# Four runs of identity multiplies on TensorE between the last output projection and the first expert

### What does this kernel compute?

```python
x = x + _L0_xattn_ref(_layernorm(x, axis=-1), ctx_2048, mask_BxS2_bk0)
x = x + _L0_attn_ref(_layernorm(x, axis=-1), w_q, w_k, w_v, w_o)
x = x + _L0_ffn_ref(_layernorm(x, axis=-1), gate_w, Wg, Wu, Wd, cWg, cWu, cWd)

# _L0_ffn_ref
logits = x2d @ gate_w.T
rw, scores = softmax(logits), sigmoid(logits)
_, sel = top_k(scores, 4)
w = take_along_axis(rw, sel, axis=-1); w = w / w.sum(axis=-1, keepdims=True)
large = _moe(x, Wg, Wu, Wd, cw_large)      # 32 experts, inner width 192
small = _moe(x, cWg, cWu, cWd, cw_small)   # 16 experts, one for each pair, inner width 128
return large + 0.05 * small
```

### What does the change do?

A helper `warm(n)` multiplies the 128x128 float32 identity by itself n times into PSUM bank 2, which nothing reads afterwards before it is written again. It is called four times: 28 multiplies behind the ranks of the last tile but one, 24 behind the last logits, 22 behind a new wait for the list of expert 2, and 24 behind the turned rows of expert 0. The wait for the list is the only new one.

```diff
+            def warm(n):
+
+                for _ in range(n):
+                    nc.tensor.matmul(xb[:, 0:P], ident[:, :], ident[:, :], start=True, stop=True)
+
             tiles(pe, step)
             end = Tile(T // 2 - 1, 1)
             ranks(end.ahead(-1))
+            warm(28)
             fill(T - 1, "xn3T", "tail", turn(xn3[:, end.par, :]), (sig["ln3_done"], T + CREDIT))
             logits(T - 1, end, "tail")
+            warm(24)
             ranks(end)
@@
             pe.wait_ge(counted, 1)
+            pe.wait_ge(idx_loaded[2], DMA)
+            warm(22)
             turn_rows(Expert(0, 0))
+            warm(24)
 
             def step(x):
                 if x.ahead(1) is not None:
                     turn_rows(x.ahead(1))
                 gate_up(x)
```

### What does the profiler show before the change?

One profiled execution on the slowest core, in us unless ns is written; L12 is line 12 of the kernel. 1 busy time (PEld: TensorE's weight loads), 2 busy tenths in 40 slices (PEclk: granted clock), 3 DMA queues, 4 the chain that ended last, 5 costly groups with the idle time before them and its releaser, 6 DMA issues.

```text
span 628.2 us, 13891 instructions
## 1 busy us (share of the span) xinstructions
PE 563.3 (90%) x4734; PEld 486.8 (77%) x4735; DVE 408.2 (65%) x817; ACT 292.8 (47%) x487; POOL 256.0 (41%) x211
## 2 busy tenths in 40 slices
PE   4799999999999985049999999999999999999972
PEld 3586876868778574049999999999999999999961
DVE  2435566668666665857778657856887678875631
ACT  1332423333333221136766655846677576674510
POOL 5000012123021322351667475655665655765342
PEclk9999999999999998559999999999999999999987
DMA  9901230303201001655997999779888799887452
GB/s 244 276 11 35 87 120 3 121 18 103 88 31 52 2 35 38 181 167 146 240 258 183 222 225 255 177 182 250 236 202 225 173 256 255 206 223 177 96 128 27
DMA packets 94961, 93.54 MB, mean 149 GB/s; under 512 B 30590, under 2 KB 64382, under 8 KB 94929
## 3 DMA queue, kind: packets, MB, share of 16 engines
q1 hardware_dynamic: 81232, 76.26, 42.3%
q0 software_dynamic: 13696, 16.85, 14.2%
HBM read 85.66 MB, written 18.40 MB: 166 GB/s over the span
## 4 chain that ended last, share of the span: by engine, by line
PE 77%; DMA 5%; DVE 5%; issue 4%; ACT 4%; POOL 2%; SPq 1%; ACTq 0%; DVEq 0%; POOLq 0%
PE bank L947 12%; PE bank L909 11%; PE bank L742 9%; PE tpair L684 6%; PE bank L711 6%; PE bank L921 5%; PE pair L921 5%; PE pair L909 5%; PE bank L772 4%; PE bank L725 2%; PE tpair L883 2%; PE bank L734 2%; PE pair L761 2%; PE bank L791 1%; DMA probs_buf<-in_L_attn_w_o_dram 1%
## 5 line engine op out<-in xcount | busy, mean ns | idle before, releaser
L609 POOL DMA_INDIRECT out_dram<-ctx_sb,back x64 | 129.8, 2028 | 111.3 <-issue 52.3
L596 POOL DMA_INDIRECT ctx_sb<-xn_scratch,idx x64 | 69.3, 1083 | 34.0 <-issue 25.8
L519 POOL TENSOR_TENSOR rstd<-vare,neghalf 128x1 f32<-128x1 f32 x24 | 13.4, 560 | 159.1 <-DVE vare L1186 158.8
L909 PE MATMUL bank<-xT_hi,gu_hi 128*128 128x208 f32 x256 | 72.9, 285 | 2.6 <-DVE probs_buf L1442 2.6
L909 PE MATMUL bank<-xT_hi,gu_lo 128*128 128x208 f32 x256 | 70.6, 276 | 0.0
L909 PE MATMUL bank<-xT_lo,gu_hi 128*128 128x208 f32 x256 | 70.6, 276 | 0.0
L570 POOL DMA_INDIRECT list_scratch<-entry,slot x32 | 32.9, 1028 | 49.7 <-issue 23.3
L909 PEld LDWEIGHTS bank<-xT_hi,gu_hi 128*128 128x128 f32 x256 | 49.9, 195 | 3.3 <-DVE probs_buf L1442 2.6
L883 PE MATMUL tpair<-ident,ctx_sb 128*128 128x128 f32 x128 | 32.9, 319 | 20.0 <-DMA ctx_sb<-xn_scratch,idx 20.0
L909 PEld LDWEIGHTS bank<-xT_lo,gu_hi 128*128 128x128 f32 x256 | 49.6, 194 | 0.0
L909 PEld LDWEIGHTS bank<-xT_hi,gu_lo 128*128 128x128 f32 x256 | 49.6, 194 | 0.0
(11 more groups left out here) (226 smaller groups left out, 1571.9 us busy)
## 6 DMA issues: line engine op xcount, KB each, us to landing
wvT<-in_L_ffn_Wd_dram SPq DMA_DIRECT2D x33, 256.0 KB, 4.8
wvT<-in_L_ffn_Wd_dram SPq DMA_DIRECT2D x66, 128.0 KB, 5.7
ctx_sb<-in_ctx_dram SPq DMA_DIRECT2D x8, 1024.0 KB, 5.2
wqT<-in_L_ffn_Wg_dram SPq DMA_DIRECT2D x17, 384.0 KB, 3.8
wqT<-in_L_ffn_Wu_dram SPq DMA_DIRECT2D x17, 384.0 KB, 4.2
wkT<-in_L_ffn_Wg_dram SPq DMA_DIRECT2D x16, 384.0 KB
wkT<-in_L_ffn_Wu_dram SPq DMA_DIRECT2D x16, 384.0 KB
woT<-in_L_ffn_cWg_dram SPq DMA_DIRECT2D x17, 256.0 KB, 4.8
```

The source lines that it names most:

```text
L596: return nc.gpsimd.indirect_dma_start(dst, None, xn_dram, bass.IndirectOffsetOnAxis(ap=at, axis=0), bounds_check=B * S - 1, oob_is_err=False)
L609: return nc.gpsimd.indirect_dma_start(of, bass.IndirectOffsetOnAxis(ap=at, axis=0), src, None, bounds_check=B * S - 1, oob_is_err=False, c ...
L909: last = nc.tensor.matmul(dst, lhsT(pw, c), xT[px][:, c, x.par, :], start=(c == 0 and n == 0), stop=(c == NC - 1 and n == 2))
```

### What were the times without the change?

| | |
|---|---|
| time, median of 3 runs (lowest to highest) | 630.1 us (628.65 to 635.03) |
| profiled execution, its own time | 630.23 us |
| span in the profile | 628.2 us |
| TensorE busy | 563.3 us (90%) |
| VectorE / ScalarE / GpSimd busy | 65% / 47% / 41% |
| TensorE busy, 245 to 250 / 250 to 255 / 255 to 270 / 270 to 275 / 275 to 280 us | 1.87 / 1.35 / 0 / 1.64 / 3.43 us |
| granted TensorE clock, 225 to 245 / 245 to 250 / 250 to 280 / 280 to 290 us | 1.00 / 0.59 / 0.50 / 1.00 |

### Faster or slower?

Run time went up by 0.66%.

The changed kernel took 635.62 us (median of 20 runs, 633.41 to 639.67) against 630.86 us before (20 runs, 627.79 to 638.43): a ratio of 1.0066, 95% interval 1.0049 to 1.0082. It is slower by two thirds of a per cent. The profiled execution took 633.41 us, with a span of 631.4 us. TensorE was busy for 584.5 us (93%) instead of 563.3 us (90%): busier and slower.

What follows compares the result with a forecast made beforehand. From 243.4 to 280 us TensorE mostly waits on the last tile's routing, scatter and gathers. Lists' 2.2 us plus about 4 of bursts, less 1 to 2 from full clock, cost 4 to 5 us: 634.4 us, range 629 to 638.5.

Steps and rivals of the forecast that it cites:

- The price of a multiply: One float32 identity multiply at full clock takes about 0.23 us, so the bursts take 6.5, 5.6, 5.1 and 5.6 us.
- The case on the other side: If a repeated identity multiply takes only half of 0.23 us, all bursts fit into their waits, giving about 628.4 us.
- Routing: Last tile: ranks near 257.8 instead of 254.7, slots 259.6 instead of 257.1; scatter, lists and gathers about 2.2 us later.
- The bursts past the gathers: Third and fourth bursts outlast the gathers of the experts' rows, adding about 4 us beyond the lists' 2.2 us.
- The fourth burst's part: Behind expert 0's turned rows, the burst adds 5.6 us where the wait for expert 1's gather held about 4.
- The third burst's part: The burst starts at the lists with the clock at half, lasts some 7 us and passes expert 0's gather.
- What the clock gives back: Full clock returns about 1.4 us on the last tile's turn and logits; the sum takes off 1 to 2 for expert 0.
- Nothing takes it back later: Behind the delayed start of the experts, TensorE is busy without gaps that could take the 4 to 5 us back.
- The sum: Lists' 2.2 us, about 4 more of bursts, less 1 to 2 us for expert 0 at full clock: 4 to 5 us.
- the term for the lists: The last scatter starts about 2.2 us later, and the lists come as much later: 2.2 us of the loss.
- that for the bursts: Bursts running past the experts' gathers add about 4 us more to the loss.

### Why was the prediction right in its outcome, and where its steps were off?

**The main cause.** Of the four bursts, the first two (28 and 24 multiplies) stand in the routing of the last tile, the third (22, behind the new wait for the list of expert 2) and the fourth (24, behind the turned rows of expert 0) in the waits for the gathers of the experts' rows. The third and fourth are longer than what these waits hold. With them cut from 22 and 24 multiplies to 12 and 7, and all else of the change kept, the kernel took 632.06 us against 631.94 us before (1.0006, 0.9980 to 1.0032), where the whole change took 635.62 against 630.86 (1.0066, 1.0049 to 1.0082). All moments below are counted from one mark, the start of the ranks of the last tile but one. Expert 0's products are done 4.58 us later with the long bursts and 0.00 us later with the cut ones, and the 317.1 us of work behind them shift with them.

**The price of a multiply: right.** The prediction took 0.23 us for one float32 identity multiply at full clock. 28 of them took 6.50 us and 24 took 5.61 us, which is 0.23 each. The case on the other side, that a repeated identity costs half of that and everything fits, fell with it.

**Routing: the step that failed first.** The prediction had the last scatter (GpSimd's write of the last tile's choices to the lists) start 2.2 us later, and lists and gathers with it. The scatter started 1.60 us later, and the lists' loads came only 0.62 us later. Two things were mis-sized. First, the ranks came 2.56 us later (forecast 3.1), but the slots 1.80 and not 2.5: in the kernel before, VectorE took the ranks up only 1.01 us after they began (255.69 against 254.68), as it was still at the weights of the choices, and in the changed kernel 0.25 us after (257.25 against 257.00). This slack of 0.76 us took up a part of the delay. Second, the scatter itself was shorter: one of its four issues had taken 1.93 us in the profile before, and all took 0.96 to 0.97 after. The long one had begun 0.12 us behind a VectorE instruction of 1.22 us; in the changed kernel the same issue began 0.06 us ahead of that instruction. This gain of about 1 us was luck, which nothing in the prediction had counted on. With the full routing bursts kept and the expert bursts cut, expert 1's rows came 1.4 us late, and the full clock paid for it. What the routing bursts cost alone stays open: with only these two the kernel took 635.61 us against 634.37 us (1.0032, 0.9999 to 1.0065).

**The bursts past the gathers: too small.** The prediction counted about 4 us beyond the lists' delay. Expert 1's rows were turned 6.07 us later, of which 0.62 us were the lists: 5.45 us. Of these, 4.11 us had been lost by the turn of expert 0's rows, and 1.34 us came behind it. The fourth burst's part was near: 5.6 us less a wait of about 4, so 1.6, against 1.34. Its wait was misread, however: 4.11 us is the gather from issue to landing, while TensorE waited 3.34 us for it; what made up for that was the turn of expert 0's rows, 0.92 us at full clock instead of 1.64. The third burst's part, which leaves some 2.4 us of the 4, was the one too small. The burst waits for the third list and so began 2.95 us behind the lists' loads, where the first list had landed after 1.79 us in the kernel before, and it took 7.69 us (forecast some 7). The gather of expert 1 no longer set anything: expert 1's rows simply came when third burst, expert 0's turn and fourth burst had run one behind the other. With both expert bursts alone the products were done 3.8 us later than before, with the third alone 2.65, and with the fourth alone 3.4 (1.4 of them from a late gather ahead of it): each outlasts its wait by itself, and they are not simply added.

**What the clock gives back: right in this kernel.** On turn and logits of the last tile the forecast was 1.4 us: the granted clock stood at 1.00 from 245 to 255 us (0.59 and 0.50 before), and the two took 0.60 and 1.08 us instead of 1.08 and 1.92, together 1.3 us less. On expert 0 the forecast was 1 to 2 us; from expert 1's turn to the end of expert 0's products passed 4.97 us instead of 6.46. The Trainium skill, in "TensorE: Matmul & The Clock Gate", section "Part 1: The HAM clock gate", says that the throttled clock is the default and that activity releases it. The traces agree: the granted clock stood at 0.50 while TensorE waited for the lists, and at 1.00 from the end of the third burst on. It is not a gift to count on, though: with the third burst alone the clock fell again during the products, and they took 6.68 us. Nor is the price of the half clock fixed: with the two routing bursts alone, long or cut, the same stretch took 7.72 and 7.80 us.

**Nothing takes it back later: right.** From expert 0's products to the last down product 317.1 us passed in both kernels.

**The sum.** 0.62 + 5.45 - 1.49 = 4.58 us in the traces; the medians differ by 4.8 us, and the forecast was 4.3 us (634.4 against 630.1). It came out near because the term for the lists was 1.6 us too large and that for the bursts 1.5 us too small. That the two errors cancel was luck.

### What carries over to other kernels?

In these traces TensorE was kept at full clock, or brought back to it, with work of no use, but such work has to end before what the engine waits for arrives. Even then no kernel here was faster clear of noise: with the expert bursts alone, cut to 12 and 7 multiplies, the ratio was 0.9974 (0.9944 to 1.0005). Size such work by the wait in the trace, with the price of one instruction at the clock that it will run at (the third burst started at half and took 0.35 us for each multiply, not 0.23), and remember that what matters is the wait that ends last, not the first.

When an engine ahead of a shared resource gets faster, look at what it releases. Here routing bursts cut to 16 and 14 multiplies made the slots 1.3 us earlier and, with them, the next weights' request, which in the trace met gathers whose lists had not moved; the kernel with these bursts alone was slower (636.79 us against 631.94, 1.0077, 1.0053 to 1.0100). That the collision is the cause is read from traces; no run isolated it.

### What did the runs show that was not expected?

**The clock after a burst.** Two kernels with a gap of 1.4 to 1.5 us between a burst and expert 1's rows went different ways: with cut expert bursts and the routing bursts left out the granted clock fell to a mean of 0.60 (282.5 to 285 us), with the routing bursts kept it stayed at 1.00 from 275 us on. With the third burst alone TensorE had been idle for 2.09 us and then worked for 1.7 us when its products slowed down. The gap alone does not tell whether the clock stays.

**GpSimd's issues behind VectorE's.** In the changed kernel one issue of a gather took 2.47 us where the others took about 1, and it had begun just after VectorE's `gu_lo`. VectorE first, then GpSimd:

```profile
270.92 1.76 DVE L1436 TENSOR_TENSOR gu_lo<-wqT,gu_hi 128x1536 fp32r<-128x1536 f32 x1
```

```profile
271.10 2.47 POOL L596 DMA_INDIRECT ctx_sb<-xn_scratch,idx  x1 [0.30 <-issue]
```

It ended 0.89 us behind the end of `gu_lo` (273.57 against 272.68), nearly the time of an undisturbed issue. With the cut routing bursts alone the issue of 2.57 us ended 0.92 us behind `gu_lo` in the same way, and in the kernel before the issue of 1.93 us in the last scatter ended 0.83 us behind the VectorE instruction beside it (262.75 against 261.92). The Trainium skill, in "SBUF — State Buffer", section "SBUF: two separate sides", says that a VectorE instruction with two inputs in SBUF and a GpSimd instruction that reads SBUF share a pair of ports, and that the one that starts first keeps it for its whole length while the other is blocked. The three traces look like that where VectorE started first. Where the issue started first, by 0.06 us in the changed kernel's last scatter, neither was longer (0.96 us, and 1.23 us against 1.22 before), so the page's other half, a VectorE instruction held up by GpSimd, does not show there; GpSimd's times in a profile are rough. No run here took one of these VectorE instructions away to show the cause.
